# Attention and feed-forward block on 8 cores: three tiles of the second head group move into the first group's ring, and GpSimd splits the queries

## The chip, the cores and the metric

The kernel runs on the 8 cores of one Trainium2 chip. Each core computes 512 of the 4096 rows of the result; the cores exchange nothing. The time is the device time of the slowest core in microseconds, the median of three runs. A core has five engines that run their own instruction streams and wait for each other by semaphores: TensorE (PE, matrix products into PSUM), VectorE (DVE), ScalarE (ACT), GpSimd (POOL) and SyncE (SP, which here issues transfers).

## The reference

```
x = L0_attn_inputs                                   # (4, 1024, 128) float32
n = layernorm(x)                                     # per row, 16 heads of 8 channels
q, k, v = n * rotation, n * entangle, n              # per head and channel
x = x + softmax(q k^T / sqrt(8)) v                   # attention over the 1024 rows of a sequence
n = layernorm(x)
h = n (ternary w_fc * scale)^T + gate * (n v^T fast_b^T u^T)
x = x + (relu(h)^2) (ternary w_proj * scale)^T
```

## The kernel before

**Tiling.** A core holds one sequence: 1024 keys in 8 tiles of 128 rows, and 512 of them as its queries. The 16 heads lie in four groups of four. Scores are made transposed, 128 keys by 512 queries of one head, one PSUM bank each; ScalarE takes the exponential (line 454) from PSUM into `E`, and TensorE multiplies `E` with the values (line 616) into one bank that collects the four heads of a group. Normalising is left to the end, by a column of ones beside the values.

**First group.** Its scores are float32 products (`score_quad`, line 526): four heads at once in four row groups of the array, from `K0` and `Q0S`, which hold a head's 8 channels in 32 rows. Its 8 tiles go through a ring of 7 PSUM banks (`first_banks`, `first_runs`): tile `jt` takes the next four banks, and its exponentials are one instruction for its first bank and then one for each run of neighbouring banks.

**Later groups.** Their scores are bf16 (`score`, line 596). Keys and queries are split into three bf16 parts each, written into six places of `KS` and `QS`, and SyncE moves them across partitions into `KT` and `QT`, two transfers each for a group (`move`, line 341). From then on work goes by units of two banks in a ring of six: group 1 and 2 have 16 units each, group 3 has two passes of 8. TensorE scores three units ahead. Other work of TensorE (weight transposes, the outputs of earlier groups, the first steps of the feed-forward part) is hung on unit numbers, `OUT_AT`, `W_AT`, `FFN_T_AT`, `FFN_H_AT`.

**The order around the change.** VectorE makes the shifted queries `Q0S` (868) and the second half of `K0` (849), then splits the keys (`split_keys`, 873 to 880, with one copy out of PSUM for the low-rank product at 875 between), then the queries (`split_queries`, 884 to 892), then reads the flag and works on the weights. GpSimd meanwhile copies the values of all four groups into `V` (`values`, 399), centres the rows (404), clears a part of `att` (406) and waits for the weight masks (410). SyncE waits for the keys and issues three `KT` transfers, waits for the queries and issues two `QT`, then the rest in turn.

**TensorE's loop** over the first group, lines 682 to 689: wait for the first exponential of tile `jt`, score tile `jt + 1`, wait for the rest of `jt`, multiply `jt` with the values. Then `score(0)`, the first unit of group 1, and the loop over units. Group 1's first unit waits for the group's four transfers (line 591), its first product for the group's values (line 609).

Of the kernel before, what the change touches and what calls it, by code (L numbers as in the profile page):

```python
# [19 lines left out]
P = 128  # L20
# [54 lines left out]
def units_of_tile(G):  # L75

    return [[(0, 2), (1, 3)]] if width_of(G) == QW else [[(0,), (1,)], [(2,), (3,)]]
# [5 lines left out]
E_BANKS = BANKS * SLOTS  # L83


def first_banks(jt):
    return [(HG * jt + h) % FIRST_RING for h in range(HG)]


def first_runs(jt):  # L90

    banks, runs = first_banks(jt), [[0], [1]]
    for h in range(2, HG):
        if banks[h] == banks[h - 1] + 1:
            runs[-1].append(h)
        else:
            runs.append([h])
    return runs


UNITS = [(G, jt, banks) for G in range(1, len(OUTPUTS)) for jt in range(TILES) for banks in units_of_tile(G)]


def unit_bank(n):
    return (HG + BANKS * n) % RING


def unit_slot(n):
    return (HG * TILES + BANKS * n) % E_BANKS

EXPS = [(first_banks(jt)[run[0]], len(run), (HG * jt + run[0]) % E_BANKS, jt + 1) for jt in range(TILES) for run in first_runs(jt)]
FIRST_EXPS = [sum(len(first_runs(j)) for j in range(jt)) for jt in range(TILES + 1)]
EXPS += [(unit_bank(n), BANKS, unit_slot(n), TILES + n + 1) for n in range(len(UNITS))]


PLACES = {(0, jt, h): (first_banks(jt)[h], (HG * jt + h) % E_BANKS, 0) for jt in range(TILES) for h in range(HG)}
PLACES.update({(G, jt, h): (unit_bank(n) + bk, unit_slot(n) + bk, i) for n, (G, jt, banks) in enumerate(UNITS)
               for bk, heads in enumerate(banks) for i, h in enumerate(heads)})  # L120

# [1 line left out]
UNSHIFTED = len(first_runs(0))  # L123


OUT_AT = [33, 41]
W_AT = [17, 25]
FFN_T_AT = 43
FFN_H_AT = 45
WARM_UP = [15, 2, 2, 2]  # L130


def build(nc, x_in, rot, ent, fast_b, w_fc, w_proj, u_in, v_in, gate, out):
    with ExitStack() as ctx:
# [3 lines left out]
        def sem(name):  # L138
            return ctx.enter_context(nc.semaphore(name))
# [3 lines left out]
        def bank(i):  # L143
            return psum[:, HALF * i:HALF * (i + 1)]
# [148 lines left out]

        c_pre, c_general, c_weights, c_centre, c_main = (sem(f"c_{n}") for n in ("pre", "general", "weights", "centre", "main"))
        c_add = sem("c_attention_added")
        m_max = sem("m_maxima")
        m_made, m_read = sem("m_made"), sem("m_read")

# [27 lines left out]
        @block.sync  # L326
        def _(sp):
            load_rows(sp, 0)
            for column, src in ((rot_c, rot), (ent_c, ent)):
                sp.dma_start(column[:, :], src.rearrange("h (d o) -> (h d) o", o=1)).then_inc(s_wr, 16)  # L330
            sp.dma_start(fb_sb[:, :], fast_b).then_inc(s_fbu, 16)
            sp.dma_start(u_sb[:, :, :], u_in.rearrange("(t p) r -> p t r", p=P)).then_inc(s_fbu, 16)
            sp.dma_start(v_sb[:, :], v_in).then_inc(s_lw, 16)
            sp.dma_start(gate_c[:, :], gate.rearrange("(a b) -> a b", a=1).to_broadcast([RANK, 1])).then_inc(s_lw, 16)
            sp.dma_start(wfc[:, :, :], w_fc.rearrange("(t p) c -> p t c", p=P)).then_inc(s_w, 16)
            sp.dma_start(wpj[:, :], w_proj).then_inc(s_w, 16)

            def move(rows, places, pairs):
                for x in pairs:
                    c = D * HEADS[1 + x // GP][2 * (x % GP)]  # L340
                    sp.dma_start(rows[:, x, :], places[c:c + 2 * D, :, :]).then_inc(s_moved[x // GP], 16)

            sp.wait_ge(s_preset, 2)
            sp.wait_ge(s_ks, 1)
            move(KT, KS, range(0, GP + 1))
            sp.wait_ge(s_qs, 1)
            move(QT, QS, range(0, GP))
            move(KT, KS, range(GP + 1, 2 * GP))
            move(QT, QS, range(GP, 2 * GP))
# [11 lines left out]
        def _(pool):  # L361
# [37 lines left out]
                    last = nc.gpsimd.tensor_copy(V[:, :, HG * g:HG * (g + 1), :][:, :, slots, at:at + D], channels)  # L399
                last.then_inc(s_v[g], 1)  # L400

            for g in range(GROUPS):
                values(g)
            nc.gpsimd.tensor_tensor(out=centred[:, :, :], in0=X[:, 0:OT, :], in1=mv[:, 0:OT, 0:1].to_broadcast([P, OT, C]),
                                    op=ALU.subtract).then_inc(s_centred, 1)
# [71 lines left out]
        def _(pe):  # L477
# [66 lines left out]
            def maxima():  # L544
# [16 lines left out]
                for g in range(GROUPS):  # L561
# [20 lines left out]
                                                           QM[:, t, 2 * i:2 * i + 2, :, :].rearrange("p h d s -> p (h d s)"), ident16[:, :])  # L582
                    made(last)

            def score(n):

                G, jt, banks = UNITS[n]
# [91 lines left out]

            pe.wait_ge(s_xc, 2)  # L680
            pe.wait_ge(s_q0, 2)
            for jt in range(TILES - 1):

                pe.wait_ge(s_E, FIRST_EXPS[jt] + 1)
                if jt + 1 == OT:
                    pe.wait_ge(s_k0, 2)
                score_quad(jt + 1, Q0S).then_inc(s_S, 1)
                pe.wait_ge(s_E, FIRST_EXPS[jt + 1])
                pv(0, jt)

            score(0)
            pe.wait_ge(s_E, FIRST_EXPS[TILES])
            for ahead in range(1, BUFFERS):
                score(ahead)
            pv(0, TILES - 1)

            ahead = BUFFERS
            for n, (G, jt, _) in enumerate(UNITS):
                if n % 2 == 1:
                    pe.wait_ge(s_E, FIRST_EXPS[TILES] + n + 1)  # L700
                    while ahead < len(UNITS) and ahead <= n + BUFFERS:
                        score(ahead)
                        ahead += 1
                    other_work(n)
                    if width_of(G) == QW:
                        pv(G, jt - 1)
                    pv(G, jt)
# [26 lines left out]
        class Chain:  # L734
# [12 lines left out]
            def link(self, ins):  # L747
                self.then(ins)
                self.ready()

        @block.vector
        def _(dve):
# [127 lines left out]
                    last = nc.vector.tensor_copy(KS[:, place, :], KS[:, source, :])  # L880
                last.then_inc(s_ks, 1)

            def split_queries():
                ch.link(nc.vector.tensor_scalar(qt_full[:, :], XT[:, 0:OWN], w_c[:, 0:1], None, ALU.mult))
                ch.link(nc.vector.tensor_copy(QS[:, 0, :], qt_full[:, :]))
                ch.link(nc.vector.tensor_tensor(out=qt_rest[:, :], in0=qt_full[:, :], in1=QS[:, 0, :], op=ALU.subtract))
                ch.link(nc.vector.tensor_copy(QS[:, 1, :], qt_rest[:, :]))
                nc.vector.tensor_tensor(out=QS[:, 2, :], in0=qt_rest[:, :], in1=QS[:, 1, :], op=ALU.subtract)
                dve.wait_ge(s_shifts, 2)
                nc.vector.tensor_copy(QS[:, PARTS, :], shift_part[:, 0:1].to_broadcast([P, OWN]))  # L890
                for place, source in ((3, 0), (5, 0), (4, 1)):
                    last = nc.vector.tensor_copy(QS[:, place, :], QS[:, source, :])
                last.then_inc(s_qs, 1)

            split_keys()
            split_queries()
            nc.vector.tensor_copy(ident16[:, :], ident[:, :]).then_inc(s_id16, 1)
            dve.wait_ge(s_flag, 1)
            general = dve.value_load(flag[0:1, 0:1], min_val=0, max_val=1)
# [195 lines left out]
```

## Time and profile before

| | us |
|---|---|
| median of three runs (lowest, highest) | 90.44 (90.25, 90.49) |
| the profiled execution | 91.44 |
| its span, first to last instruction of the slowest core (7) | 89.7 |
| spans of the eight cores | 87.1 to 89.7 |
| ScalarE busy in the slowest core | 71.7 (80%) |
| TensorE busy (matrix products) | 79.2 (88%) |
| VectorE busy, GpSimd busy | 41.4 (46%), 23.3 (26%) |

The profile shows one execution, in the slowest core unless another is named. Engines are called by their short names; "psum<-E,V" is what an instruction writes and reads. An instruction's duration runs from its start until its results are written, and includes the time that it stands still at the start because something it needs is taken; what it waits for by semaphore lies before its start and is shown in brackets as idle time, with what ended it. The start of an instruction can lie a little ahead of the end of the one before it on the same engine.

### The profile page before, as it was taken

What the parts mean: (1) busy time and instruction counts of PE and PEld (TensorE: products, weight loads), DVE (VectorE), ACT (ScalarE), POOL (GpSimd) and SP (SyncE); (2) the same over time, 40 slices, a digit from 0 to 9 for tenths busy, and PEclk for the clock granted to TensorE, in tenths of its full rate; (3) what the DMA queues carried; (4) which work ended last, traced back from release to release, by engine and by line L of the source; (5) the groups of instructions that cost most, each with busy time, mean ns of one, the idle gap of its engine ahead of it and who ended that gap; (6) DMA issues with size and microseconds to landing.
All of it is one profiled execution on the core that took longest, in us unless ns stands there. A gap on an engine that the chain in (4) does not pass through costs nothing.

```text
span 89.7 us, 1608 instructions; the slowest of 8 cores (87.1 to 89.7 us)
## 1 busy us (share of the span) xinstructions
PE 79.2 (88%) x635; PEld 28.8 (32%) x635; DVE 41.4 (46%) x120; ACT 71.7 (80%) x87; POOL 23.3 (26%) x40
## 2 busy tenths in 40 slices
PE   3988895999999997888878899899889999999970
PEld 1335344220222211111111221132254444568960
DVE  4288969999879607700000030030058025567460
ACT  4937824673898999999999999999999999807540
POOL 5829029910003999970000000000000000000030
PEclk9999998556999999999999999999999999999999
DMA  0765000002978998700000000000000000000003
GB/s 0 233 124 137 0 0 7 4 7 32 130 183 137 107 174 156 142 7 0 0 0 0 0 0 7 0 0 0 0 0 7 0 0 0 0 0 7 0 0 117
DMA packets 3898, 3.85 MB, mean 43 GB/s; under 512 B 1184, under 2 KB 2736, under 8 KB 3888
## 3 DMA queue, kind: packets, MB, share of 16 engines
q1 hardware_dynamic: 3744, 3.45, 20.3%
q10 hardware_dynamic: 144, 0.26, 0.8%
q8 instruction: 7, 0.11, 0.5%
q14 instruction: 3, 0.02, 0.1%
HBM read 1.09 MB, written 0.26 MB: 15 GB/s over the span
## 4 chain that ended last, share of the span: by engine, by line
ACT 51%; PE 36%; DMA 5%; DVE 4%; issue 1%; DVEq 0%; ACTq 0%
ACT E L454 48%; PE psum L616 11%; PE psum L526 11%; DMA X<-in_x 5%; PE psum L644 4%; PE psum L647 4%; ACT XN L435 2%; PE psum L596 2%; DVE bn L762 2%; PE psum L541 1%; PE psum L640 1%; ACT XT L439 1%; PE psum L623 1%; PE psum L532 1%; DVE Q L844 1%
## 5 line engine op out<-in xcount | busy, mean ns | idle before, releaser
L454 ACT ACTIVATE E<-psum 128x1024 f32<-128x1024 f32 (+2 forms) x64 | 57.7, 1069 | 3.8 <-PE psum L526 3.6
L616 PE MATMUL psum<-E,V 128*32 128x512 f32 (+1 forms) x320 | 35.1, 529 | 0.1
L596 PE MATMUL psum<-QT,KT 64*128 64x512 bf16 (+1 forms) x128 | 14.7, 327 | 4.2 <-ACT E L454 4.2
L419 POOL TENSOR_TENSOR y<-projected,X 128x256 f32<-128x256 f32 x1 | 0.7, 726 | 46.3 <-ACT projected L472 46.3
L616 PEld LDWEIGHTS psum<-E,V 128*32 128x32 f32 x320 | 7.5, 110 | 16.3 <-issue 9.2
L596 PEld LDWEIGHTS psum<-QT,KT 64*128 64x128 bf16 x128 | 4.3, 94 | 23.3 <-ACT E L454 22.2
L1025 DVE COPY W<-psum 128x512 f32<-128x512 f32 x2 | 1.4, 693 | 21.0 <-PE psum L633 21.0
L526 PE MATMUL psum<-Q_with_shift,K 32*128 32x512 f32 x56 | 9.9, 781 | 0.9 <-ACT E L454 0.9
L481 PE MATMUL psum<-warm 128*128 128x512 bf16 x21 | 6.7, 468 | 1.5 <-DVE warm L754 1.5
L971 DVE COPY o_sb<-psum 128x256 f32<-128x256 f32 (+1 forms) x3 | 1.5, 513 | 9.0 <-PE psum L616 9.0
L414 POOL TENSOR_TENSOR w_above<-w_above,w_below 128x512 f32<-128x512 f32 x2 | 2.9, 1467 | 10.0 <-DVE w_below L963 10.0
L526 PEld LDWEIGHTS psum<-Q_with_shift,K 32*128 32x128 f32 x56 | 2.6, 217 | 7.0 <-ACT E L454 5.9
L647 PE MATMUL psum<-W,relu 128*128 128x128 f32 x32 | 4.2, 278 | 0.0
L644 PE MATMUL psum<-fT,W 128*128 128x256 f32 x16 | 4.2, 392 | 0.0
L647 PEld LDWEIGHTS psum<-W,relu 128*128 128x128 f32 x32 | 3.9, 191 | 0.2
L481 PEld LDWEIGHTS psum<-warm 128*128 128x128 bf16 x21 | 2.4, 120 | 4.3 <-issue 2.1
L399 POOL COPY V<-XN 128x128 f32<-128x128 f32 (+1 forms) x6 | 2.6, 484 | 4.0 <-DVE shift_all L861 4.0
L454 ACT ACTIVATE E<-psum,shift_all 128x512 f32<-128x512 f32 (+1 forms) x2 | 2.1, 1110 | 1.8 <-PE psum L678 1.8
L1006 DVE TENSOR_TENSOR w_fc<-w_fc,low_rank 128x512 f32<-128x512 f32 x1 | 1.8, 1750 | 3.6 <-POOL w_fc L416 3.6
L385 POOL TENSOR_TENSOR rstd<-var,neg_half 128x2 f32<-128x2 f32 x4 | 2.7, 700 | 1.9 <-DVE var L774 1.9
L435 ACT ACTIVATE XN<-X,neg_mean_over_deviation,rstd 128x128 f32<-128x128 f32 x4 | 1.6, 482 | 1.8 <-DVE neg_mean_over_deviation L779 1.8
L644 PEld LDWEIGHTS psum<-fT,W 128*128 128x128 f32 x16 | 2.8, 190 | 0.9 <-issue 0.6
(126 smaller groups left out, 81.8 us busy)
## 6 DMA issues: line engine op xcount, KB each, us to landing
KT<-KS SPq DMA_DIRECT2D x6, 256.0 KB, 4.9
QT<-QS SPq DMA_DIRECT2D x6, 128.0 KB, 4.4
X<-in_x ACTq DMA_DIRECT2D x1, 256.0 KB, 4.3
X<-in_x SPq DMA_DIRECT2D x1, 256.0 KB, 4.1
w_fc<-in_L_ffn_w_fc SPq DMA_DIRECT2D x1, 256.0 KB, 3.9
w_proj<-in_L_ffn_w_proj SPq DMA_DIRECT2D x1, 256.0 KB, 4.6
out<-y SPq DMA_DIRECT2D x2, 128.0 KB, 1.8
u_sb<-in_L_ffn_u SPq DMA_DIRECT2D x1, 32.0 KB, 4.2
```

What stands on the lines that cost most here:

```text
L385: nc.gpsimd.tensor_tensor(out=rstd[:, tiles], in0=var[:, tiles], in1=neg_half[:, 0:STEP], op=ALU.pow).then_inc(s_rstd, 1)
L399: last = nc.gpsimd.tensor_copy(V[:, :, HG * g:HG * (g + 1), :][:, :, slots, at:at + D], channels)
L414: nc.gpsimd.tensor_tensor(out=o, in0=x, in1=z, op=op).then_inc(s_step, 1)
L435: nc.scalar.activation(XN[:, t, :], X[:, t, :], ACT.Identity, bias=nmr[:, t:t + 1], scale=rstd[:, t:t + 1]).then_inc(s_norm[0], 1)
L454: nc.scalar.activation(E[:, at:at + banks, :].rearrange("p k n -> p (k n)"), psum[:, HALF * first:HALF * (first + banks)], ACT.Exp, bias=s ...
L481: nc.tensor.matmul(ps, warm[:, 0:P], warm[:, :], start=True, stop=True)
L526: last = nc.tensor.matmul(bank(at), K0[rows, P * jt:P * (jt + 1)], queries[rows, :], start=True, stop=True, tile_position=(QUAD_ROWS * h, 0))
L596: last = nc.tensor.matmul(bank(unit_bank(n) + bk)[:, width * i:width * (i + 1)], KT[rows, x, P * jt:P * (jt + 1)], QT[rows, x, P * tiles[0 ...
L616: last = nc.tensor.matmul(o_bank[VW * h:VW * (h + 1), columns], V[:, jt, HG * g + h, :], E[:, at, width * i:width * (i + 1)], start=start, ...
L644: return nc.tensor.matmul(ps, W1[:, P * c:P * (c + 1)], fT[:, f, :], start=True, stop=True)
L647: return nc.tensor.matmul(ps, relu2[:, f, c, P * t:P * (t + 1)], W2[:, c, :], start=c == 0, stop=c == HC - 1)
L1006: wc.link(nc.vector.tensor_tensor(out=wfc[:, :, :], in0=wfc[:, :, :], in1=low_rank[:, :, :], op=ALU.add))
```

## The change

The list `FIRST_TILES` takes the place of the loop over the first group's 8 tiles: float32 tiles 0 to 4, then in turn float32 tile 5, tile 0 of group 1, float32 tile 6, tile 1 of group 1, float32 tile 7, tile 2 of group 1. All 11 go through the ring of 7 banks. The units that these three tiles of group 1 made up (six) leave `UNITS`, the unit numbers of the other work go down by six, and the ring of units begins at the bank behind the last of the 11 tiles. The wait for group 1's transfers now stands ahead of the scores of its tile 0, which are made between the float32 tiles 5 and 6.

The queries are split by GpSimd, directly behind the first group's values and ahead of the other groups' values, in the same nine steps as before, with `tensor_tensor` against a broadcast column for the first. VectorE splits the keys only. SyncE issues two `KT` transfers ahead of the wait for the queries in place of three.

```diff
+MIXED = 3
+FIRST_TILES = [(0, jt) for jt in range(TILES - MIXED)]
+FIRST_TILES += [tile for i in range(MIXED) for tile in ((0, TILES - MIXED + i), (1, i))]
...
-UNITS = [(G, jt, banks) for G in range(1, len(OUTPUTS)) for jt in range(TILES) for banks in units_of_tile(G)]
+UNITS = [(G, jt, banks) for G in range(1, len(OUTPUTS)) for jt in range(TILES) for banks in units_of_tile(G)
+         if (G, jt) not in FIRST_TILES]
+
+FIRST_FREE = (first_banks(len(FIRST_TILES) - 1)[-1] + 1) % RING
 def unit_bank(n):
-    return (HG + BANKS * n) % RING
+    return (FIRST_FREE + BANKS * n) % RING
...
-OUT_AT = [33, 41]
-W_AT = [17, 25]
-FFN_T_AT = 43
-FFN_H_AT = 45
+OUT_AT = [33 - 2 * MIXED, 41 - 2 * MIXED]
+W_AT = [17 - 2 * MIXED, 25 - 2 * MIXED]
+FFN_T_AT = 43 - 2 * MIXED
+FFN_H_AT = 45 - 2 * MIXED
...
             sp.wait_ge(s_ks, 1)
-            move(KT, KS, range(0, GP + 1))
+            move(KT, KS, range(0, GP))
             sp.wait_ge(s_qs, 1)
             move(QT, QS, range(0, GP))
-            move(KT, KS, range(GP + 1, 2 * GP))
+            move(KT, KS, range(GP, 2 * GP))
...
-            for g in range(GROUPS):
+            def split_queries():
+                done = 0
+
+                def link(ins):
+                    nonlocal done
+                    ins.then_inc(c_queries, 1)
+                    done += 1
+                    pool.wait_ge(c_queries, done)
+
+                link(nc.gpsimd.tensor_tensor(out=qt_full[:, :], in0=XT[:, 0:OWN], in1=w_c[:, 0:1].to_broadcast([P, OWN]), op=ALU.mult))
+                link(nc.gpsimd.tensor_copy(QS[:, 0, :], qt_full[:, :]))
+                link(nc.gpsimd.tensor_tensor(out=qt_rest[:, :], in0=qt_full[:, :], in1=QS[:, 0, :], op=ALU.subtract))
+                link(nc.gpsimd.tensor_copy(QS[:, 1, :], qt_rest[:, :]))
+                nc.gpsimd.tensor_tensor(out=QS[:, 2, :], in0=qt_rest[:, :], in1=QS[:, 1, :], op=ALU.subtract)
+                pool.wait_ge(s_shifts, 2)
+                nc.gpsimd.tensor_copy(QS[:, PARTS, :], shift_part[:, 0:1].to_broadcast([P, OWN]))
+                for place, source in ((3, 0), (5, 0), (4, 1)):
+                    last = nc.gpsimd.tensor_copy(QS[:, place, :], QS[:, source, :])
+                last.then_inc(s_qs, 1)
+
+            values(0)
+            pool.wait_ge(s_xc, 1)
+            pool.wait_ge(s_wc, 1)
+            split_queries()
+            for g in range(1, GROUPS):
                 values(g)
...
+            def score_tile(G, jt):
+                if G == 0:
+                    return score_quad(jt, Q0S)
+                if jt == 0:
+                    pe.wait_ge(s_moved[G - 1], 16 * 2 * GP)
+                for h in range(HG):
+                    at, _, _ = PLACES[G, jt, h]
+                    rows, x = slice(ROWS * (h % 2), ROWS * (h % 2 + 1)), GP * (G - 1) + h // 2
+                    last = nc.tensor.matmul(bank(at), KT[rows, x, P * jt:P * (jt + 1)], QT[rows, x, :],
+                                            start=True, stop=True, tile_position=(rows.start, 0))
+                return last
...
-            for jt in range(TILES - 1):
+            for k, (G, jt) in enumerate(FIRST_TILES[:-1]):
 
-                pe.wait_ge(s_E, FIRST_EXPS[jt] + 1)
-                if jt + 1 == OT:
+                pe.wait_ge(s_E, FIRST_EXPS[k] + 1)
+                if FIRST_TILES[k + 1] == (0, OT):
                     pe.wait_ge(s_k0, 2)
-                score_quad(jt + 1, Q0S).then_inc(s_S, 1)
-                pe.wait_ge(s_E, FIRST_EXPS[jt + 1])
-                pv(0, jt)
+                score_tile(*FIRST_TILES[k + 1]).then_inc(s_S, 1)
+                pe.wait_ge(s_E, FIRST_EXPS[k + 1])
+                pv(G, jt)
...
             split_keys()
-            split_queries()
```

## Rows read from the trace of the kernel before

**Rows 1.** Cores: span in us from first to last instruction, mean granted TensorE clock

```profile
core 1: 88.3 us, clock 1.000
core 2: 89.0 us, clock 0.978
...
core 7: 89.7 us, clock 0.962
```

**Rows 2.** Page, the chain that ended last: shares of the span by engine

```profile
ACT 51%; PE 36%; DMA 5%; DVE 4%; issue 1%; DVEq 0%; ACTq 0%
```

**Rows 3.** Timeline, ACT of core 7: start us, us, instruction, count, [idle before, what ended it]

```profile
28.06 1.94 ACT L454 ACTIVATE E<-psum 128x512 f32<-128x512 f32 x2 [0.25 <-PE psum L526]
...
32.25 45.96 ACT L454 ACTIVATE E<-psum 128x512 f32<-128x512 f32 x50 [0.19 <-PE psum L526]
...
34.08 1.95 ACT L454 ACTIVATE E<-psum 128x1024 f32<-128x1024 f32 x2
```

**Rows 4.** Timeline, PE of core 7

```profile
28.92 1.14 PE L526 MATMUL psum<-Q_with_shift,K 32*128 32x512 f32 x8
30.05 1.06 PE L616 MATMUL psum<-E,V 128*32 128x512 f32 x8
...
34.25 0.61 PE L596 MATMUL psum<-QT,KT 64*128 64x512 bf16 x4 [0.74 <-ACT E L454]
```

**Rows 5.** Timeline, DVE and PE of core 1

```profile
13.77 0.54 DVE L849 TENSOR_SCALAR K<-XT,of_first_heads,of_other_heads 128x512 f32<-128x512 f32 x1
...
15.67 1.14 PE L526 MATMUL psum<-Q_with_shift,K 32*128 32x512 f32 x8 [0.93 <-ACT E L454]
...
27.14 1.14 PE L526 MATMUL psum<-Q_with_shift,K 32*128 32x512 f32 x8
```

**Rows 6.** Timeline, SPq of core 7; below, those issues alone: KB each, us to landing

```profile
21.25 0.57 SPq L341 DMA_DIRECT2D KT<-KS  x1
...
24.21 1.66 SPq L341 DMA_DIRECT2D QT<-QS  x1
25.91 1.33 SPq L341 DMA_DIRECT2D QT<-QS  x1
...
KT<-KS SPq DMA_DIRECT2D x1, 256.0 KB, 5.6
...
QT<-QS SPq DMA_DIRECT2D x1, 128.0 KB, 4.8
QT<-QS SPq DMA_DIRECT2D x1, 128.0 KB, 3.7
```

**Rows 7.** Timeline, DVE of core 7

```profile
13.52 0.54 DVE L849 TENSOR_SCALAR K<-XT,of_first_heads,of_other_heads 128x512 f32<-128x512 f32 x1
13.97 0.92 DVE L873 CAST KS<-XT 128x1024 bf16<-128x1024 f32 x1
...
15.54 1.22 DVE L876 TENSOR_TENSOR XR<-XT,KS 128x1024 f32<-128x1024 f32 x1
16.79 1.42 DVE L877 CAST KS<-XR 128x1024 bf16<-128x1024 f32 x1
...
19.38 1.09 DVE L880 COPY KS<-KS 128x1024 bf16<-128x1024 bf16 x3
```

**Rows 8.** Timeline, POOL of core 7

```profile
15.22 0.40 POOL L399 COPY V<-XN 128x256 f32<-128x256 f32 x1
15.59 2.06 POOL L404 TENSOR_TENSOR centred<-X,mv 128x512 f32<-128x512 f32 x1
...
31.79 1.27 POOL L414 TENSOR_TENSOR w_above<-w_below,w_fc 128x512 f32<-128x512 f32 x1
33.14 1.04 POOL L416 TENSOR_TENSOR w_fc<-w_above,ws 128x512 f32<-128x512 f32 x1
```

**Rows 9.** Timeline, PE of core 2

```profile
15.27 1.14 PE L526 MATMUL psum<-Q_with_shift,K 32*128 32x512 f32 x8 [0.93 <-ACT E L454]
16.61 2.68 PE L616 MATMUL psum<-E,V 128*32 128x512 f32 x8 [0.20 <-ACT E L454]
```

More of the change, by code:

```diff
@@ L83, with first_banks, first_runs @@
 E_BANKS = BANKS * SLOTS
[L86 to L92, printed above, removed]
+MIXED = 3
+FIRST_TILES = [(0, jt) for jt in range(TILES - MIXED)]
+FIRST_TILES += [tile for i in range(MIXED) for tile in ((0, TILES - MIXED + i), (1, i))]
+def first_banks(k):
+    return [(HG * k + h) % FIRST_RING for h in range(HG)]
+def first_runs(k):
+    banks, runs = first_banks(k), [[0], [1]]
     for h in range(2, HG):
@@ L98, in first_runs @@
     return runs
-UNITS = [(G, jt, banks) for G in range(1, len(OUTPUTS)) for jt in range(TILES) for banks in units_of_tile(G)]
+UNITS = [(G, jt, banks) for G in range(1, len(OUTPUTS)) for jt in range(TILES) for banks in units_of_tile(G)
+         if (G, jt) not in FIRST_TILES]
+FIRST_FREE = (first_banks(len(FIRST_TILES) - 1)[-1] + 1) % RING
 def unit_bank(n):
-    return (HG + BANKS * n) % RING
+    return (FIRST_FREE + BANKS * n) % RING
 def unit_slot(n):
[L109 to L118, printed above, removed]
+    return (HG * len(FIRST_TILES) + BANKS * n) % E_BANKS
+EXPS = [(first_banks(k)[run[0]], len(run), (HG * k + run[0]) % E_BANKS, k + 1) for k in range(len(FIRST_TILES)) for run in first_runs(k)]
+FIRST_EXPS = [sum(len(first_runs(j)) for j in range(k)) for k in range(len(FIRST_TILES) + 1)]
+EXPS += [(unit_bank(n), BANKS, unit_slot(n), len(FIRST_TILES) + n + 1) for n in range(len(UNITS))]
+PLACES = {(G, jt, h): (first_banks(k)[h], (HG * k + h) % E_BANKS, 0) for k, (G, jt) in enumerate(FIRST_TILES) for h in range(HG)}
 PLACES.update({(G, jt, h): (unit_bank(n) + bk, unit_slot(n) + bk, i) for n, (G, jt, banks) in enumerate(UNITS)
@@ L295, in build @@
         c_add = sem("c_attention_added")
+        c_queries = sem("c_queries_split")
         m_max = sem("m_maxima")
@@ L681, in _ @@
             pe.wait_ge(s_q0, 2)
-            for jt in range(TILES - 1):
-                pe.wait_ge(s_E, FIRST_EXPS[jt] + 1)
-                if jt + 1 == OT:
+            for k, (G, jt) in enumerate(FIRST_TILES[:-1]):
+                pe.wait_ge(s_E, FIRST_EXPS[k] + 1)
+                if FIRST_TILES[k + 1] == (0, OT):
                     pe.wait_ge(s_k0, 2)
-                score_quad(jt + 1, Q0S).then_inc(s_S, 1)
-                pe.wait_ge(s_E, FIRST_EXPS[jt + 1])
-                pv(0, jt)
+                score_tile(*FIRST_TILES[k + 1]).then_inc(s_S, 1)
+                pe.wait_ge(s_E, FIRST_EXPS[k + 1])
+                pv(G, jt)
             score(0)
-            pe.wait_ge(s_E, FIRST_EXPS[TILES])
+            pe.wait_ge(s_E, FIRST_EXPS[-1])
             for ahead in range(1, BUFFERS):
                 score(ahead)
-            pv(0, TILES - 1)
+            pv(*FIRST_TILES[-1])
             ahead = BUFFERS
@@ L699, in _ @@
                 if n % 2 == 1:
-                    pe.wait_ge(s_E, FIRST_EXPS[TILES] + n + 1)
+                    pe.wait_ge(s_E, FIRST_EXPS[-1] + n + 1)
                     while ahead < len(UNITS) and ahead <= n + BUFFERS:
@@ L881, in split_keys @@
                 last.then_inc(s_ks, 1)
[L883 to L893, printed above, removed]
             split_keys()
-            split_queries()
             nc.vector.tensor_copy(ident16[:, :], ident[:, :]).then_inc(s_id16, 1)
```

## The prediction

> **What bounds the kernel now.** I read the list of cores first. The slowest core, 7, takes 89.7 us and core 1 takes 88.3; the profiled execution is 91.44 us, 1.74 more than its longest span, and the median of the runs is 90.44 us. What sets the cores apart is TensorE's clock: core 1, at a granted clock of 1.000, ends at 88.3, core 2 at 89.0 with 0.978, core 7 at 89.7 with 0.962 [rows 1]. So against core 1 core 2's short fall to the lower level (1.2 GHz) costs 0.7 us, core 7's longer one 1.4 us. The reader is to see that the slowest core can change from run to run, and that a shift which reaches all cores is not hidden by it.
>
> The chain of waits is ScalarE's exponentials for half the span (51%), with TensorE for 36% [rows 2]. ScalarE's timeline shows where it is not full: before the exponentials of the sixth and eighth float32 tile it sits idle 0.25 and 0.19 us, each time until TensorE's scores; from 32.25 us it is never idle again [rows 3]. TensorE's timeline tells why: a float32 tile holds it for a score quad (28.92 to 30.05) and 1.06 us of product with the values, some 2.1 us, a tile of the second group for 0.61 and 1.06, and there TensorE waits for ScalarE [rows 4].
>
> **What the new order can gain.** A float32 tile's exponentials, one bank and then three, run 32.25 to the next start at 34.08, 1.83 us; then 48 units of two banks go from 34.08 to 78.21, 0.92 us each, the same per tile [rows 3]. The new order has, from the sixth float32 tile on, six tiles in the ring: 6 x 1.83 = 11.0 us if ScalarE never waits (two of them, the second group's second and third, wrap round the ring and take three instructions in place of two, which I leave out). Now the same work stands from 28.06 to the start of the seventh unit, 34.08 + 6 x 0.92 = 39.6: 11.5. So 0.5 us at most are to be had, somewhat less with the wraps, and only if the second group's operands are there in time.
>
> **When they are needed.** The second group's first tile now comes where float32 tile 6 was scored: 28.92 us in core 7 and 27.14 in core 1 [rows 4, 5]. TensorE waits there for all four transfers of the group, with the product for the sixth float32 tile queued behind the wait. In the kernel before they land at 21.25 + 5.6 = 26.9 (second KT) and 25.91 + 3.7 = 29.6 us (second QT) [rows 6]: too late by 0.7 us in core 7 already, so the change must bring them forward. It does two things for that: the third KT transfer no longer goes ahead of QT, and the queries are split on GpSimd beside the keys on VectorE.
>
> **What the split costs.** The question is whether the two engines really work beside each other. They don't [rows 7, 8]. GpSimd's subtraction at line 404 starts at 15.59 while VectorE's at line 876 runs 15.54 to 16.75; it ends at 17.65, 0.90 after VectorE's end, and a product of that size alone takes 1.04. VectorE's next cast (line 877) starts at 16.79 and ends at 18.20, 0.55 after GpSimd's end. So the later one stands still until the earlier one ends, less about 0.14 us at each handover, and they take turns. The cast at line 873 (0.92 instead of 0.55 + 0.14 = 0.69) shows the same against GpSimd's copies.
>
> In the kernel before GpSimd has little left behind line 404, so only part of the key split suffers and it ends at 20.47 [rows 7]. Now GpSimd has work through the whole of it: a product (1.04), two subtractions (1.27 each, as the addition of two tiles at 31.79), two casts and four copies of 512 columns. Rows show a copy of 256 columns at 0.40; 512 lie between 0.40 and 0.80, and I take 0.6 [rows 8]. GpSimd starts as line 849 lets go, at 14.06 - 0.14 = 13.92, after the first values, which stand ahead of the queries. Up to VectorE's last copy the turns hold, on VectorE, 2 x 0.69 for the casts, 2 x 1.22 for the subtractions and 1.2 for the three copies (1.09 of their row, and the overlap between them given up), 5.0 in all, and on GpSimd 1.04 + 0.6 + 1.27 + 0.6 + 1.27 + 3 x 0.6 = 6.58 us. With 13 handovers of 0.14 and 0.1 for a gap: 13.92 + 5.0 + 6.6 - 1.8 + 0.1 = 23.8 us for the keys, 3.3 us later than now. The queries end one GpSimd copy later, about 24.4, hidden behind the issue of the two KT transfers (the second took 0.57 [rows 6], the first takes about as long). The copy of the low-rank product (line 875) reads PSUM and runs beside.
>
> The last three turns, bf16 copies on both sides, are in no row as a pair; if they ran beside each other the keys would be ready some 1.3 us sooner (three GpSimd copies, less the handovers), at 22.5. The nearest row (a VectorE cast against a GpSimd copy) says turns, so I keep 23.8; with GpSimd copies of 0.40 or 0.80 (five in the sum) it is 22.8 or 24.8, and with both low ends 21.9. The Trainium skill, page "SBUF — State Buffer", section "Who interferes with whom", says that VectorE's copies in its two-port modes and its operations with two SBUF inputs shut GpSimd out for the whole instruction, and the other way round. By that rule the last turns count too, and the sum would be 23.8; by an unlocked reading of the unseen pair it would be 22.5.
>
> From the keys to the landing: the second KT transfer landed 26.85 - 20.47 = 6.4 us after the keys; the two QT landed 0.6 apart (24.21 + 4.8 and 25.91 + 3.7) [rows 6, 7]. Behind KT that is 6.4 + 2 x 0.6 = 7.6. By the issues it is 0.1 + 2 x 0.6 for the KT and 1.66 for the first QT until the last is issued, and 4.8 (the longer landing of the two) from there: 7.8. I take 7.8, with 0.4 to either side. Core 1 is 0.25 later than core 7 in line 849 (13.77 against 13.52) [rows 5, 7]: 23.8 + 0.25 + 7.8 = 31.85. That is 4.7 us after its 27.14; in core 7 it is 31.6, 2.7 after 28.92. All cores now start from the landing, and the early differences of the clock are gone.
>
> From there on the work is as before: core 1 has 88.3 - 27.14 = 61.15 us from that score to its end. The gain of the new order is used up at the restart: TensorE does 0.61 + 1.06 + 1.14 until the float32 scores are there, ScalarE has nothing to do for 0.6 and is through the first tile at 0.6 + 1.83; after that the tiles follow at ScalarE's pace but for 0.3 and 0.2, so that the seventh unit comes 0.6 + 5 x 1.83 + 0.5 and the wraps, 10.3 to 10.7 us, after the landing, as now (28.92 to 39.6). Core 1 ends at 93.0, and with 1.74 the time is **94.75 us**.
>
> Then the clock. TensorE stands still for that whole 4.7 us, since the product behind the wait is queued too, and this profile has a fall after a far shorter stop: core 2's product with the values takes 2.68 instead of 1.06 us soon after a stop of 0.93 at 15 us, though core 1 made the same stop and kept its clock [rows 1, 5, 9]. After the restart TensorE is on the path, so a fall costs what it cost there, 0.7 to 1.4; I take 1.0: **95.8 us**. The Trainium skill, "TensorE: Matmul & The Clock Gate", Part 1, has an idle TensorE fall to its lower level and come back when it is busy; by that rule 95.8, without it 94.75.
>
> What else moves costs nothing: GpSimd's other values (four copies) come at about 25 us and are wanted after 32; the centred rows are wanted only when the first output is read; VectorE ends its keys when it now ends its queries, so the weights keep their place; and the later groups' transfers have the 16 units of a group as cover.
>
> **The rivals.** *No fall of the clock*: as worked out, 94.75; this is what core 1 did after its stop at 15 us. *A lighter lock*: the last copies pass each other and GpSimd is quick, keys at 21.9, landing 21.9 + 0.25 + 7.4 = 29.55, end 90.7, time 92.45. For it: no row has bf16 on GpSimd. Against it: every pair that rows show took turns. *Faster*: GpSimd does not hold VectorE up, the keys stay at 20.5 and the data land by 28.9, which is where it decides in the slowest core; then 0.4 comes off the median, 90.05. Against it stand [rows 7, 8], and 20.47 + 7.8 = 28.3 shows how thin the margin is. *No difference*: a landing some tenths later than that eats the gain, 90.4.
>
> **How the numbers follow.** Late data with a fall of the clock: 0.5, 95.8, its own range 94.3 to 97.6 (the latest keys and landing add 1.4, the longer fall 0.4). Late data at full clock: 0.26, 94.75. Lighter lock: 0.12, 92.45. No difference (0.3% is what a measurement tells from none): 0.05. Faster: 0.07. The range reaches from the lighter lock to the latest landing, 92.4 to 97.6. Faster 0.07, same 0.05, slower 0.88.
>
> **What would show it.** In VectorE's timeline the key split's casts and subtractions of 1.5 to 2.3 us and its end near 24 (right), or near 20.5 (wrong). In GpSimd's, subtractions of some 2.3 us. A wait of TensorE of 2.5 to 5 us before the first bf16 scores in all cores, ended by a transfer; spans that agree more closely than now; half-rate score quads after it or not. If the keys land before 27 us in core 1, the whole forecast falls.

## The result, and the profile after

| | us |
|---|---|
| before, median (lowest, highest) | 90.47 (90.25, 91.15) |
| changed, median (lowest, highest) | 96.73 (96.53, 96.88) |
| ratio, 95% interval | 1.068 (1.063 to 1.073) |
| changed, the profiled execution; its span (core 1) | 96.76; 94.8 |

The change makes the kernel 6.3 us slower; 95.8 was forecast, with 92.4 to 97.6 as the range. Some executions are in a slower state of the chip, and the ratios, here and below, compare only the others, while the medians are of all, so that a ratio can differ a little from that of the medians.

In the changed kernel the lines have moved: the exponential is L487, the score quad L559, the product with the values L661, the second group's scores in the ring L626, the keys' split L918 to L925, the queries' split L420 to L428, the moves L350. First the list of cores of the changed kernel (span, mean granted clock), to be held against [rows 1]:

```profile
core 1: 94.8 us, clock 0.964
...
core 7: 94.3 us, clock 0.982
```

No core keeps a clock of 1.000 any more (the highest is 0.982), and the spans lie within 1.7 us of each other (93.1 to 94.8), where they were 2.6 apart: all cores share one loss. From the page, the granted clock in 40 slices and the chain that ended last, against [rows 2]:

```profile
PEclk9999999999999555999999999999999999999999
...
ACT 40%; PE 33%; DVE 12%; DMA 5%; issue 3%; SPq 3%; DVEq 1%
```

ScalarE has gone from 51% to 40% of the chain, and VectorE from 4% to 12%, with SyncE's issues behind it: the chain now runs through the keys' split and the transfers. Three slices, at 31 to 38 us, are at the lower clock level. VectorE's timeline in core 1 (start us, us, instruction, count) shows where that part of the chain comes from, against [rows 7]:

```profile
14.04 1.53 DVE L918 CAST KS<-XT 128x1024 bf16<-128x1024 f32 x1
...
16.21 2.14 DVE L921 TENSOR_TENSOR XR<-XT,KS 128x1024 f32<-128x1024 f32 x1
18.39 0.98 DVE L922 CAST KS<-XR 128x1024 bf16<-128x1024 f32 x1
19.41 2.07 DVE L923 TENSOR_TENSOR KS<-XR,KS 128x1024 bf16<-128x1024 f32 x1
21.40 2.32 DVE L925 COPY KS<-KS 128x1024 bf16<-128x1024 bf16 x3
```

GpSimd's timeline in core 1, with the queries' split:

```profile
13.78 1.24 POOL L420 TENSOR_TENSOR qt_full<-XT,w_c 128x512 f32<-128x512 f32 x1
15.09 0.95 POOL L421 CAST QS<-qt_full 128x512 bf16<-128x512 f32 x1
16.12 1.16 POOL L422 TENSOR_TENSOR qt_rest<-qt_full,QS 128x512 f32<-128x512 f32 x1
...
20.34 1.60 POOL L426 CAST QS<-shift_of_channel 128x512 bf16<-128x512 f32 x1
21.89 2.30 POOL L428 COPY QS<-QS 128x512 bf16<-128x512 bf16 x3
```

Read the two side by side: by these rows an instruction that starts while one of the other engine runs stands still until that one has ended, and ends about its lone time later, less some 0.14 us. VectorE's first subtraction ends 1.07 us after GpSimd's that ran beside it (17.28 to 18.35), and alone it takes 1.22. VectorE's three copies (2.32 us, 1.09 in [rows 7]) and GpSimd's (2.30) overlap in time, and VectorE's take twice as long: bf16 copies take turns as well. The keys are ready at 23.72 and the queries at 24.19. SyncE's two query transfers of that stretch in core 1 (min, median, max ns of one issue; first and last start in us):

```profile
L350 SPq DMA_DIRECT2D QT<-QS x2: 1806/1991/2176, 25.1 to 27.0; - x2
```

And TensorE's timeline in core 1, against [rows 4, 5]:

```profile
25.77 1.06 PE L661 MATMUL psum<-E,V 128*32 128x512 f32 x8
31.72 1.04 PE L626 MATMUL psum<-QT,KT 64*128 64x512 bf16 x4 [4.89 <-DMA QT<-QS]
32.69 1.93 PE L661 MATMUL psum<-E,V 128*32 128x512 f32 x8
34.56 2.09 PE L559 MATMUL psum<-Q_with_shift,K 32*128 32x512 f32 x8
36.58 1.65 PE L661 MATMUL psum<-E,V 128*32 128x512 f32 x8
```

TensorE stands for 4.89 us (3.3 to 4.9 in the eight cores) until the second query transfer has landed, and then runs its next steps at the lower clock level (1.04 us for 0.61, 1.93 for 1.06, 2.09 for 1.14), the fourth of them partly (1.65 for 1.06). ScalarE's timeline in core 1, against [rows 3], shows what that leaves it with:

```profile
32.80 1.94 ACT L487 ACTIVATE E<-psum 128x512 f32<-128x512 f32 x2 [4.95 <-PE psum L626]
36.72 1.94 ACT L487 ACTIVATE E<-psum 128x512 f32<-128x512 f32 x2 [1.98 <-PE psum L559]
38.81 7.78 ACT L487 ACTIVATE E<-psum 128x512 f32<-128x512 f32 x10 [0.15 <-PE psum L626]
```

It is idle for 4.95 us before the first bf16 tile and for 1.98 more before the next float32 tile. Together that is 6.9 us, a little more than the 6.3 by which the median rose: the time lies there. How long the lower level lasts differs from core to core: in cores 6 and 7 the score quad is already back at full rate (1.15 and 1.14 us).

### The profile page after: what moved, and what is told of

Its sections match the earlier page's. It is cut to its first block, busy times and chain, and to the rows that moved or that the text cites. A ratio compares the mean times of both kernels' runs of the same rounds, so it can differ in the third digit from the quotient of the medians.

```text
span 94.8 us, 1612 instructions; the slowest of 8 cores (93.1 to 94.8 us)
## 1 busy us (share of the span) xinstructions
PE 80.2 (85%) x635; PEld 28.8 (30%) x635; DVE 42.2 (44%) x111; ACT 72.0 (76%) x89; POOL 31.1 (33%) x49
## 3 DMA queue, kind: packets, MB, share of 16 engines
HBM read 1.09 MB, written 0.26 MB: 14 GB/s over the span
## 4 chain that ended last, share of the span: by engine, by line
ACT 40%; PE 33%; DVE 12%; DMA 5%; issue 3%; SPq 3%; DVEq 1%
ACT E L487 39%; PE psum L661 9%; PE psum L514 7%; DMA QT<-QS 5%; PE psum L689 4%; PE psum L692 4%; PE psum L559 3%; SPq L350 3%; DVE KS L925 2%; DVE XR L921 2%; PE psum L626 2%; PE psum L641 2%; DVE KS L918 2%; DVE K L894 1%; DVE KS L922 1%
## 5 line engine op out<-in xcount | busy, mean ns | idle before, releaser
L487 ACT ACTIVATE E<-psum 128x1024 f32<-128x1024 f32 (+2 forms) x66 | 58.1, 1031 | 8.5 <-PE psum L626 5.1
L661 PE MATMUL psum<-E,V 128*32 128x512 f32 (+1 forms) x320 | 35.9, 536 | 0.7 <-ACT E L487 0.6
L641 PE MATMUL psum<-QT,KT 64*128 64x256 bf16 (+1 forms) x116 | 12.9, 321 | 3.3 <-ACT E L487 3.3
L661 PEld LDWEIGHTS psum<-E,V 128*32 128x32 f32 x320 | 7.4, 110 | 17.2 <-issue 9.2
L641 PEld LDWEIGHTS psum<-QT,KT 64*128 64x128 bf16 x116 | 3.9, 94 | 19.7 <-ACT E L487 18.6
L559 PE MATMUL psum<-Q_with_shift,K 32*128 32x512 f32 x56 | 8.9, 710 | 0.9 <-ACT E L487 0.9
L514 PE MATMUL psum<-warm 128*128 128x512 bf16 x21 | 7.9, 536 | 1.5 <-DVE warm L799 1.5
L626 PE MATMUL psum<-QT,KT 64*128 64x512 bf16 x12 | 2.2, 458 | 4.9 <-DMA QT<-QS 4.9
L559 PEld LDWEIGHTS psum<-Q_with_shift,K 32*128 32x128 f32 x56 | 2.4, 200 | 6.9 <-ACT E L487 4.2
L487 ACT ACTIVATE E<-psum,shift_all 128x512 f32<-128x512 f32 (+1 forms) x2 | 2.1, 1112 | 1.8 <-PE psum L723 1.8
L408 POOL COPY V<-XN 128x128 f32<-128x128 f32 (+1 forms) x6 | 2.0, 370 | 4.0 <-DVE shift_all L906 4.0
(128 smaller groups left out, 92.5 us busy)
```

Source lines behind the costliest of these rows:

```text
L487: nc.scalar.activation(E[:, at:at + banks, :].rearrange("p k n -> p (k n)"), psum[:, HALF * first:HALF * (first + banks)], ACT.Exp, bias=s ...
L514: nc.tensor.matmul(ps, warm[:, 0:P], warm[:, :], start=True, stop=True)
L559: last = nc.tensor.matmul(bank(at), K0[rows, P * jt:P * (jt + 1)], queries[rows, :], start=True, stop=True, tile_position=(QUAD_ROWS * h, 0))
L626: last = nc.tensor.matmul(bank(at), KT[rows, x, P * jt:P * (jt + 1)], QT[rows, x, :], start=True, stop=True, tile_position=(rows.start, 0))
L641: last = nc.tensor.matmul(bank(unit_bank(n) + bk)[:, width * i:width * (i + 1)], KT[rows, x, P * jt:P * (jt + 1)], QT[rows, x, P * tiles[0 ...
L661: last = nc.tensor.matmul(o_bank[VW * h:VW * (h + 1), columns], V[:, jt, HG * g + h, :], E[:, at, width * i:width * (i + 1)], start=start, ...
```

## The experiments

Each ratio is against runs of the kernel before on the same chip in the same session (medians 90.87 for the first four, 90.98 for the next three, 90.99 for the last two).

**The order alone.** The queries go back to VectorE, behind the keys, as before; the order of tiles stays.

```diff
-            split_queries()            # on GpSimd, ahead of values(1)
...
             split_keys()
+            split_queries()            # on VectorE
```

> The new order of tiles with the queries split on VectorE again, behind the keys; the third KT transfer stays behind the QT. Theory (the two engines take turns, late data stop every core): keys at 20.5 us as before, queries at 24.2, the group's data land at about 29 instead of 31.7, TensorE stops for about 2 us instead of 3.3 to 4.9 in a core without an early fall of the clock, and the time is 92.0, up to 93 if the clock falls after the stop. Rival (the order itself is slow, by the wraps of the ring or by TensorE): above 95 with the stop gone or short. Rival (the order gains and the stop costs nothing in the slowest core): 90.0.

Measured 91.79 us, ratio 1.013 (1.004 to 1.023). The keys are ready at 19.8 to 21.2 us, as in the kernel before, and of the wait there are 0.5 to 1.9 us left in seven cores and nothing in core 2; in core 0 it is this, in TensorE's timeline:

```profile
28.74 0.61 PE L603 MATMUL psum<-QT,KT 64*128 64x512 bf16 x4 [0.61 <-DMA QT<-QS]
```

So with VectorE doing both, the data land at 28.74 in core 0, where the changed kernel has them at 31.56, and in no core is there a half rate behind the wait. By the ratio the order alone costs 1.2 us (0.4 to 2.1); the rest of the loss needs GpSimd's part.

**The split alone.** GpSimd splits the queries, but the order of tiles is that of before.

```diff
-MIXED = 3
+MIXED = 0
```

> The old order of tiles, with the queries split on GpSimd. Theory: keys at 23.8 us, data at 31.7 as in the changed kernel, but they are wanted only by the first unit, which stood at 31.3 us in core 1 and 33.1 in core 7: a stop of 0 to 0.5 us and a time of 90.4 to 91. Rival (GpSimd's longer work delays something else, the values or the weights): 92 or more, with a wait outside the group's transfers.

Measured 91.00 us, ratio 1.002 (0.997 to 1.006). The keys are as late as in the changed kernel (23.3 to 23.8), but TensorE's timeline in core 1 has nothing to wait for (of the eight cores only core 0 waits for the transfers, 0.51 us):

```profile
31.96 0.39 PE L641 MATMUL psum<-QT,KT 64*128 64x512 bf16 x2
```

The old order wants the second group only at 32 us; the last float32 tiles are the cover of the late split, and the new order takes that cover away. By the ratios neither part alone costs more than 1.2 us; both together cost 6.3.

**No queries.** The split of the queries is left out (`QS` is cleared at the start and stays zero, so the later groups' scores are zero), SyncE does not wait for it, and the order stays new.

```diff
-            sp.wait_ge(s_qs, 1)
...
-            split_queries()
```

> The changed kernel without the split of the queries: QS is cleared at the start, so the later groups' scores are zero; all transfers and products are made. Theory: GpSimd is free of the queries, the keys are ready at about 20.3 us, data at about 28; TensorE stops for about 1 us in a core without an early fall of the clock and not at all in one with it; 90 to 91.5. Rival (the keys are late for another reason than GpSimd's queries): keys at 23 or later and 96.

Measured 91.71 us, ratio 1.009 (1.005 to 1.013). TensorE's and VectorE's timelines in core 2:

```profile
27.95 0.61 PE L602 MATMUL psum<-QT,KT 64*128 64x512 bf16 x4 [1.55 <-DMA QT<-QS]
```

```profile
18.98 1.09 DVE L901 COPY KS<-KS 128x1024 bf16<-128x1024 bf16 x3
```

The keys end at 20.1 there, and at 20.1 to 21.1 in the eight cores, against 22.9 to 24.2 in the changed kernel: it is GpSimd's nine instructions that make them 3.2 us later in the mean. Even so the first bf16 scores come only at 27.9 to 29.1 us in this kernel and in the one with the order alone, and TensorE still waits for the data (0.61 in the row above, 1.55 here): the order wants them sooner than either can have them. The time is a little above the expected 90 to 91.5.

**The queries behind the keys.** GpSimd waits for the keys before it starts.

```diff
             pool.wait_ge(s_wc, 1)
+            pool.wait_ge(s_ks, 1)
             split_queries()
```

> The changed kernel with GpSimd waiting for the finished keys before it starts on the queries. Theory of turns: the key split runs undisturbed (casts 0.69, subtractions 1.22, copies 0.42) and is through at 19.5 us; GpSimd's steps take their lone times (0.6 for a cast, 1.27 for a subtraction) and are through at about 26.8; data land at 31.5 to 32, so the time stays at 96.7 within 0.8, although nothing overlaps any more. Rival (GpSimd is slow with bf16 by itself): its steps keep the 0.95 to 1.5 us that they take in the changed kernel, and the time goes to 98 or more.

Measured 97.63 us, ratio 1.074 (1.066 to 1.081), just above the expected stretch. GpSimd's timeline in core 6, and VectorE's:

```profile
20.98 0.61 POOL L421 CAST QS<-qt_full 128x512 bf16<-128x512 f32 x1
...
22.90 0.61 POOL L423 CAST QS<-qt_rest 128x512 bf16<-128x512 f32 x1
```

```profile
14.17 0.68 DVE L919 CAST KS<-XT 128x1024 bf16<-128x1024 f32 x1
...
18.61 1.09 DVE L926 COPY KS<-KS 128x1024 bf16<-128x1024 bf16 x3
...
21.70 1.16 DVE L990 TENSOR_SCALAR wh<-ws 128x5 f32<-128x5 f32 x1
...
22.97 1.08 DVE L996 TENSOR_TENSOR w_above<-w_fc,wh 128x512 f32<-128x512 f32 x1
23.97 1.65 DVE L996 TENSOR_TENSOR w_below<-w_fc,wnh 128x512 f32<-128x512 f32 x1
```

GpSimd's two casts take 0.61 us each where they took 0.95 and 1.49 in the changed kernel, so the rival (GpSimd slow with bf16 by itself) is out. Left alone, the keys take their lone times (casts 0.68, subtractions 1.22) and end at 19.7. The surprise stands below that: VectorE's next work, the weights, takes turns with GpSimd too (1.16 us for five columns, 1.08 and 1.65 for masks; in the kernel without queries, where GpSimd is idle by then, the same take 0.17 and 0.69), so that GpSimd's last copies end at 28.7 and not at the expected 26.8. Moving the overlap doesn't remove it, and in core 6 the wait grows to 5.5 us. The queries end over 4 us later than in the changed kernel, but the data land only 0.9 us later in this core (32.58 against 31.70): SyncE issues the two query transfers in 1.19 us here, long after those of the keys, and takes 3.83 us for them in the changed kernel, directly behind those of the keys. So part of the changed kernel's lateness may lie in the place of these transfers; how much, no run here shows.

**The stop filled.** Sixteen products of 128x512, which nobody reads, stand ahead of the wait for the transfers.

```diff
                 if jt == 0:
+                    warm_up(16, bank(3))
                     pe.wait_ge(s_moved[G - 1], 16 * 2 * GP)
```

> The changed kernel with 16 products of 128x512 in front of the wait for the second group's data (3.4 us at the full rate), into banks that the tile scored next will overwrite; nothing else is changed. Theory (the stop of TensorE brings the clock down, and the half rate after the restart costs 1 to 1.5 us): the score quad after the restart takes 1.1 us instead of 2.1 in most cores, and the time falls from 96.7 to 95.3 to 95.9. Rival (the half rate is no consequence of the stop, or costs nothing since ScalarE sets the pace): 96.7 within 0.3.

Measured 94.87 us (94.47 to 95.22), ratio 1.043 (1.037 to 1.049). TensorE's timeline in core 1, and ScalarE's:

```profile
27.88 3.63 PE L514 MATMUL psum<-warm 128*128 128x512 bf16 x16
31.44 0.60 PE L627 MATMUL psum<-QT,KT 64*128 64x512 bf16 x4
31.97 1.07 PE L662 MATMUL psum<-E,V 128*32 128x512 f32 x8
32.97 1.14 PE L559 MATMUL psum<-Q_with_shift,K 32*128 32x512 f32 x8
```

```profile
32.09 1.94 ACT L487 ACTIVATE E<-psum 128x512 f32<-128x512 f32 x2 [3.14 <-PE psum L627]
34.18 3.84 ACT L487 ACTIVATE E<-psum 128x512 f32<-128x512 f32 x5 [0.15 <-PE psum L559]
38.37 12.09 ACT L487 ACTIVATE E<-psum 128x512 f32<-128x512 f32 x14 [0.36 <-PE psum L559]
```

The data are as late as before (in six cores TensorE still waits 0.18 to 1.11 us for them behind the products; in core 1 the products end about when they land), but nothing behind the wait runs at half rate in any core. This prices the fall of the clock in core 1: ScalarE's first tile starts 0.65 us after the first scores in place of 1.08, its next stop is 0.15 in place of 1.98, and the one after it 0.36 in place of 0.15: 0.43 + 1.83 - 0.21 = 2.05 us. The end says the same: 92.5 - 31.44 = 61.06 us from the first scores, against 94.8 - 31.72 = 63.08. The eight cores take 60.8 to 61.1 us from there with the stop filled and 61.9 to 63.1 in the changed kernel: the fall costs 1.1 to 2.2 us, by core.

**The data in time.** Two tiles of the second group in turn in place of three, so that they are wanted later; VectorE splits the queries, GpSimd holds its other values back until then.

```diff
-MIXED = 3
+MIXED = 2
-FIRST_FREE = (first_banks(len(FIRST_TILES) - 1)[-1] + 1) % RING
+FIRST_FREE = 0
...
+            pool.wait_ge(s_qs, 1)      # ahead of values(1); split_queries on VectorE
...
+            pe.wait_ge(s_E, FIRST_EXPS[-2] + 1)
             score(0)
```

> The queries on VectorE, GpSimd's values of the later groups and its centring put behind the queries, two tiles of each kind taking turns in place of three, the ring of units begun at bank 0. Keys at 19.5 us, queries at 23.2, data at 27.8 to 28.5; wanted at 29.3 us in a core without an early fall of the clock, so in time. Theory of the forecast (in time, the new order lets ScalarE run without gaps): 0.2 to 0.4 us faster than before. Rival (in the turns TensorE still has the values of one float32 tile and the scores of the next between ScalarE's instructions, 4.2 us for a pair in the runs so far, against 3.9 in the old order): no faster, 0 to 0.6 us slower than before, with ScalarE idle 0.3 to 0.4 us ahead of the last float32 tile.

Measured 91.04 us, ratio 0.996 (0.991 to 1.000): by the time alone this is not to be told from no difference, nor from the gain of 0.2 to 0.4 us that was expected. In no core is a wait for a transfer left. TensorE's timeline in core 0 (clock 1.000), from the second group's first tile on, and ScalarE's:

```profile
28.50 0.61 PE L604 MATMUL psum<-QT,KT 64*128 64x512 bf16 x4
29.56 1.07 PE L639 MATMUL psum<-E,V 128*32 128x512 f32 x8 [0.46 <-ACT E L465]
30.56 1.14 PE L537 MATMUL psum<-Q_with_shift,K 32*128 32x512 f32 x8
```

```profile
25.51 5.84 ACT L465 ACTIVATE E<-psum 128x512 f32<-128x512 f32 x6 [0.19 <-PE psum L537]
31.77 14.83 ACT L465 ACTIVATE E<-psum 128x512 f32<-128x512 f32 x17 [0.42 <-PE psum L537]
...
35.45 1.07 ACT L465 ACTIVATE E<-psum 128x1024 f32<-128x1024 f32 x1
```

Here the order itself is on trial, with nothing late. From the first exponential of float32 tile 5 to the first unit behind the ring (35.45) it takes 9.94 us for five tiles. In the kernel before, core 0 (clock 0.999), the same five tiles run from the first of these rows to the second, 9.64 us:

```profile
26.06 4.01 ACT L454 ACTIVATE E<-psum 128x512 f32<-128x512 f32 x4 [0.19 <-PE psum L526]
...
35.70 1.08 ACT L454 ACTIVATE E<-psum 128x1024 f32<-128x1024 f32 x1
```

So in this stretch the order gains nothing even then, and is 0.3 us the longer. From that first exponential to the end of the span the five cores at a clock of 1.000 take 61.9 to 62.0 us, and the four at 0.999 or 1.000 in the kernel before 61.7 to 62.0: no gain there either. TensorE's rows say why: it waits 0.46 us for the exponentials of float32 tile 6, then does that tile's product (1.0) and only behind it the quad of tile 7 (1.14). ScalarE has one bf16 tile for these 2.1 us, and stands for 0.42. The loop puts the score of the next tile behind the product of the one before, so these two long steps stay next to each other in TensorE's queue, and the short bf16 scores come ahead of them, not between.

**Toward a faster kernel.** If a stop of TensorE brings the clock down, the kernel before has a place for the remedy too: the stop of 0.93 us at 15 us [rows 5, 9], behind which some cores fall to the lower level. Four products of 128x512 in that stop of the kernel before:

```diff
             pe.wait_ge(s_q0, 2)
+            warm_up(4, bank(5))
```

> The kernel before with four products of 128x512 in TensorE's stop of 0.93 us ahead of the first group's second tile (0.85 us at the full rate). Theory (a stop there is what makes the clock of some cores fall): no core shows a fall, the spans lie at 87 to 88.5 us and the time is 0.7 to 1.4 us below before. Rival (the fall has another cause, or the products delay the second tile): falls as often as before and a time within 0.3 us of before, or above it.

Measured 90.66 us, ratio 0.998 (0.993 to 1.003): no gain, though the clock is 0.996 to 1.000 in all eight cores of the profiled execution. (In five of the twelve executions one core stands at 0.981; they are the five longest, 91.14 to 91.86 us.) TensorE's timeline in core 0 shows a new stop inside the quad that follows:

```profile
15.47 1.14 PE L526 MATMUL psum<-Q_with_shift,K 32*128 32x512 f32 x7
17.59 0.58 PE L526 MATMUL psum<-Q_with_shift,K 32*128 32x512 f32 x1 [0.98 <-issue]
```

It stands in all eight cores, 0.73 to 1.20 us. What it costs can be read from the first score quad to the end of the span (in core 1 of the kernel before, 88.3 - 12.56 = 75.7 us). Before, the cores at 0.999 or above take 75.3 to 75.7 us and the four with a fall 76.0 to 77.4; here all eight take 75.9 to 76.2. So the falls are gone, but every core takes about half a microsecond more than one without a fall did.

Two products in place of four:

```diff
             pe.wait_ge(s_q0, 2)
+            warm_up(2, bank(5))
```

> The kernel before with two products of 128x512 (in place of four) in TensorE's stop of 0.93 us ahead of the second score quad. Theory (the clock falls in some cores because of that stop; the four products kept it up but pushed the instruction stream so far that TensorE waited 0.73 to 0.98 us for its next instruction inside the quad): with half as many added instructions the wait for issue moves or shrinks, the cores stay near a clock of 1.0, the largest span is 88.3 or less, and the time falls by 0.5 to 1.3 us, to about 89.4 to 90.2. Rival A (any added instruction there puts a stop for issue into the early quads): a gap of 0.7 us or more, named issue, stands again in the first three quads, and the time is within 0.4 us of before. Rival B (two products are too few): the clock falls to 0.96 to 0.98 in some cores as in before, and the time is that of before.

Measured **89.51 us** (89.41 to 89.81), ratio 0.989 (0.984 to 0.994): 1.1% faster than the kernel before. The list of cores, its fastest and its slowest:

```profile
core 0: 86.5 us, clock 1.000
...
core 7: 87.8 us, clock 1.000
```

All cores stand at 0.999 or 1.000 (0.996 or above in all six executions), and from the first score quad to the end they take 74.9 to 75.5 us. In core 2 a stop for issue is still there, 0.21 us inside the product with the values, but the quad is free of it:

```profile
15.22 1.14 PE L526 MATMUL psum<-Q_with_shift,K 32*128 32x512 f32 x8 [0.41 <-ACT E L454]
16.65 0.62 PE L616 MATMUL psum<-E,V 128*32 128x512 f32 x1 [0.29 <-ACT E L454]
17.47 1.06 PE L616 MATMUL psum<-E,V 128*32 128x512 f32 x7 [0.21 <-issue]
```

Last, the four products again, but taken from the two earlier places that have two each, so that TensorE has no more instructions than before:

```diff
-WARM_UP = [15, 2, 2, 2]
+WARM_UP = [15, 2, 0, 0]
...
             pe.wait_ge(s_q0, 2)
+            warm_up(4, bank(5))
```

> The kernel before with four products of 128x512 in TensorE's stop of 0.93 us, taken from the two earlier places that had two each, so that the number of TensorE's instructions up to the second quad is that of before. Theory (it was the number of instructions that made the wait for issue): no gap named issue in the second quad, the clock at 0.99 to 1.0 in all cores after 15 us, and a time 0.5 to 1.3 us under before, about 89.4 to 90.2. Rival (the two early pairs were needed for the clock): matrix products before 15 us run at the half rate in some cores, the first exponential comes 0.5 us or more later, and the time is that of before or up to 1 us above.

Measured 92.93 us, ratio 1.024 (1.015 to 1.032): the rival, and worse than it. TensorE's timeline in core 4:

```profile
10.51 0.34 PE L517 MATMUL psum<-w_abs_by_head,squares 128*128 128x16 bf16 x8 [0.78 <-ACT squares L441]
11.46 0.51 PE L532 MATMUL psum<-ident,bounds 128*128 128x128 f32 x2 [0.61 <-DVE bounds L855]
...
12.43 2.09 PE L526 MATMUL psum<-Q,K 32*128 32x512 f32 x8
```

Without the pairs, the stops of 0.78 and 0.61 us stand bare and in this core the first quad is already at half rate, 3.8 us ahead of the four products. In the other seven cores the fall comes a little later, but still ahead of them: within the first quad in core 0 (1.70 us), in six cores within the low-rank product behind it (1.29 to 1.82 us for 1.05). The second quad's stop for issue is gone, as the theory had it; whether the count of instructions alone made it stays open, since the rate changed too.

## Why the prediction came out as it did

| core 1, us | forecast | measured |
|---|---|---|
| keys ready | 24.05 | 23.72 |
| last query transfer issued | 27.0 | 27.0 |
| data landed, first bf16 scores | 31.85 | 31.72 |
| from there to the end at full clock | 61.15 | 61.06 (the stop filled) |
| fall of the clock | 1.0 | 2.02 (63.08 - 61.06) |
| outside the span | 1.74 | 1.96 |
| time | 95.74 | 96.76 |

**The turns.** Right, and it carries the result: 23.72 for 24.05, from [rows 7, 8] alone. The open end, whether bf16 copies pass each other, is settled by VectorE's 2.32 us for three copies beside GpSimd's 2.30. One sign failed: GpSimd's subtractions were to take some 2.3 us and took 1.16 and 1.49, and VectorE's second cast took 0.98 where 1.5 to 2.3 was put. It was VectorE's subtractions (2.14 and 2.07) and GpSimd's casts (1.49 and 1.60) that stood still. The sum does not hang on that, as it adds lone times and handovers, whoever waits. The rival of a lighter lock (92.45) falls with these rows. The Trainium skill, page "SBUF — State Buffer", section "Who interferes with whom", has an exclusive lock for whole instructions; these rows agree, and so do the lone times with GpSimd behind the keys (0.68 for the cast that takes 1.53 here).

**The landing.** Right part by part: the last query transfer was issued 3.3 us after the keys where 3.0 was put, and landed 4.7 us later where 4.8 was put.

**The cover.** That GpSimd's other values, the weights and the later groups' transfers cost nothing is borne out by 61.06 against 61.15 us.

**The clock.** The mechanism is right, the term mis-sized: "a fall costs what it cost there, 0.7 to 1.4; I take 1.0". It cost 2.0 at the end of core 1, above the upper end, and 1.9 in the medians (96.73 against 94.87, from two sessions); over the eight cores it cost 1.1 to 2.2. The price came from a fall at 15 us and was read off the ends of cores, which hide that core 1 is 0.25 us behind core 7 before it [rows 5, 7]: the longer fall cost 1.65 and not 1.4. In core 1 of the changed kernel the first three half-rate steps all stand ahead of ScalarE's next float32 tile, and the 2.05 us that ScalarE lost there came through to the end in full. The rival without a fall, 94.75, is what the filled stop gave (94.87), so the two cases were the right ones and their distance too small. The other three terms missed by 0.1 to 0.2 us and cancelled (-0.13 for the landing, -0.09 to the end, +0.22 outside the span), so that the whole miss of 1.02 us in this core is the size of this term; that they cancelled is luck. The Trainium skill, "TensorE: Matmul & The Clock Gate", Part 1, has an idle TensorE fall to its lower level; the half-rate rows agree in every core here, for the stop of 3.3 to 4.9 us, and the kernel with the filled stop shows the same lateness without them.

**The gain of the order.** Wrong: "6 x 1.83 = 11.0 us if ScalarE never waits" and "0.5 us at most". ScalarE does wait, ahead of the last float32 tile 0.36 us with the stop filled and 0.42 with the data in time, where the stretch was 0.3 us longer than before. I had put the waits of 0.3 and 0.2 down to the restart only. It left the number as it was, since the gain was taken as used up there; but the rival "faster", 90.05 if the data land by 28.9 us, was priced on it, and that condition came true with two tiles in turn. The time there, ratio 0.996, would by itself still fit the 0.4 us of that rival; the rows of the stretch do not.

## What to carry to other kernels

Before work is moved to an idle engine, look in the trace for a pair of rows where both engines run at once: VectorE and GpSimd here took turns, so that the split cost both their sum. Where a new order makes TensorE wait for late data, count the wait and the fall of its clock behind it (4.9 and 2.0 us in core 1 here); filling the stop with products that nobody reads takes away the second, and only earlier data the first. An order that alternates long and short tiles gains nothing while the next long score stands directly behind the long product before it in the queue; whether it would gain with the score put ahead of the product, no run here tried.

## What was not expected of the hardware

- VectorE's small operations take turns with GpSimd as well: 1.16 us for a tensor_scalar of five columns and 1.08 to 1.65 us for the weight masks, 0.17 and 0.69 beside an idle GpSimd.
- How much hangs on TensorE's short stops: with the pairs of products taken from two early places, stops of 0.78 to 1.06 and of 0.61 us were followed by the first quad at half rate in core 4 (2.09 us) and by a fall within the next two steps in every other core; with two products of 128x512 added in the stop of 0.93 us, all eight cores stayed at 0.996 or above in six executions, and the time fell by 1.1%. With the order alone, stops of 0.5 to 1.9 us at 28 us were followed by no half rate in any core.
- Four products in the same place gained nothing: a stop of 0.73 to 1.20 us that the profile puts down to issue then stood inside the next quad. The kernel before seems to have it too, a little later: in core 1, at a clock of 1.000, the product behind that quad takes 1.81 us by TensorE's timeline where 1.06 is usual. With two products that product takes 1.40 to 1.71 us in six cores, a stop for issue of 0.2 stands in it in the other two, and no core loses its clock. What makes the stop was not settled.
